# Graph network on one core: three node rounds with the left rows second, the first gathers and edge tiles inside the node stage, biases as bf16 parts, zeros in the pass's last steps

**Profiler page.** One profiled execution on the slowest core, in us unless ns is written; L12 is line 12 of the kernel. 1 busy time (PEld: TensorE's weight loads), 2 busy tenths in 40 slices (PEclk: granted clock), 3 DMA queues, 4 the chain that ended last, 5 costly groups with the idle time before them and its releaser, 6 DMA issues. The chain is left out here.

```text
span 1503.0 us, 33209 instructions
## 1 busy us (share of the span) xinstructions
PE 1174.6 (78%) x8732; PEld 1053.9 (70%) x8741; DVE 1020.5 (68%) x2378; ACT 829.1 (55%) x2241; POOL 954.7 (64%) x947
## 2 busy tenths in 40 slices
PE   5886768978988878876996778878888878888660
PEld 3866757867877877866764668877777777778650
DVE  6332246656656565656754688899889889888956
ACT  4865526535534555545345656666666666656415
POOL 1777777776766767740003777777777777777604
PEclk9998879999989999989998999999999999989855
DMA  3433255445545545543002433333333333333101
GB/s 96 118 111 95 77 172 169 146 144 156 170 128 158 158 140 167 175 122 95 0 27 83 128 100 98 101 98 96 98 98 102 104 95 97 101 93 91 31 1 43
DMA packets 177436, 160.95 MB, mean 107 GB/s; under 512 B 23336, under 2 KB 145022, under 8 KB 177260
## 3 DMA queue, kind: packets, MB, share of 16 engines
q1 hardware_dynamic: 148076, 100.82, 23.5%
q0 software_dynamic: 29184, 58.01, 12.8%
HBM read 127.10 MB, written 34.39 MB: 107 GB/s over the span
## 5 line engine op out<-in xcount | busy, mean ns | idle before, releaser
L1209 POOL DMA_INDIRECT xl<-xl_rows,src_idx x456 | 465.3, 1020 | 284.7 <-POOLq L952 146.0
L398 POOL DMA_INDIRECT sorted_rows<-row,place_idx x456 | 461.5, 1012 | 195.6 <-issue 171.3
L483 ACT COPY row<-ps_x 125x512 f32<-125x512 f32 x114 | 66.8, 586 | 263.7 <-PE ps_x L858 250.1
L1485 PE MATMUL ps_cs<-w_e,attr_t 128*125 128x128 f32 x912 | 186.2, 288 | 3.4 <-DVE work_c L1399 3.4
L1486 PE MATMUL ps_cs<-src_sum,onehot_ct 128*125 x912 | 185.4, 287 | 0.0
L858 PE MATMUL ps_x<-x_nodes,onehot_t 128*125 x912 | 131.8, 290 | 30.6 <-issue 30.5
L663 DVE SCALAR_TENSOR_TENSOR onehot_s<-column,pair_bucket,row_in 128x128 f32<-128x128 f32 x488 | 139.0, 346 | 23.3 <-DMA row_in<-sorted_rows 11.8
L1485 PEld LDWEIGHTS ps_cs<-w_e,attr_t 128*125 128x125 f32 x912 | 148.0, 203 | 3.8 <-issue 3.8
L858 PEld LDWEIGHTS ps_x<-x_nodes,onehot_t 128*125 128x125 f32 x912 | 118.0, 199 | 45.8 <-issue 45.4
L1223 ACT ACTIVATE apart<-column,dst_lo 125x128 f32<-125x128 f32 x456 | 145.5, 395 | 4.6 <-PEq L952 4.6
L813 PE MATMUL ps_g<-row_in,onehot_s 128*128 x976 | 139.7, 289 | 9.8 <-DVE onehot_s L663 9.8
(11 more groups left out here) (322 smaller groups left out, 2280.1 us busy)
## 6 DMA issues: line engine op xcount, KB each, us to landing
row_in<-sorted_rows SPq DMA_DIRECT2D x135, 264.0 KB, 3.9
attr<-in_ea SPq DMA_DIRECT2D x456, 62.5 KB
attr_c<-in_ea SPq DMA_DIRECT2D x456, 62.5 KB
sorted_rows<-row,place_idx POOLq DMA_INDIRECT x456
xl<-xl_rows,src_idx POOLq DMA_INDIRECT x456, 3.5
xl_rows<-x_nodes SPq DMA_DIRECT2D x5, 320.0 KB, 2.5
out<-x SPq DMA_DIRECT2D x4, 320.0 KB
sorted_rows<-x SPq DMA_DIRECT2D x5, 66.0 KB, 2.0
```

Of the source, the lines that this page charges most:

```text
L398: pool.indirect_dma_start(out=m.sorted_rows.rearrange("p k w -> (p k) w"), out_offset=bass.IndirectOffsetOnAxis(ap=m.place_idx[:, k:k + 1] ...
L1209: pool.indirect_dma_start(out=xl[off % RING][:, u, :], out_offset=None, in_=m.xl_rows, in_offset=bass.IndirectOffsetOnAxis(ap=m.src_idx[:, ...
L1485: pe.matmul(out, attr_t[off % 2][:, u, :], m.w_e[:], start=True, stop=False)
```

**Timings so far.**

| what | us |
|---|---|
| runs: median of 3 | 1499.04 |
| profiled execution, its own time | 1505.04 |
| its span, first to last instruction | 1503.0 |
| PE busy, share of the span | 1174.6 (78%) |
| DVE busy | 1020.5 (68%) |
| GpSimd (POOL) busy | 954.7 (64%) |
| ScalarE (ACT) busy | 829.1 (55%) |
| mean granted TensorE clock | 0.915 of full |
| `layer0`: from to | 0 to 713.9 |
| `nodes` | 713.9 to 806.9 |
| `attend` | 806.9 to 1464.2 |
| `finish` | 1464.2 to 1503.0 |
| SP issues the last small row at | 16.78 |
| its first edge tile | 26.35 |
| PE's first tile of the loop | 36.39 |
| median us from issue to landing, `xl_rows` write / gather | 2.5 / 3.5 |

**Computes.**

```python
# layer 0
agg = segment_sum(x[dst], src) / (deg[:, None] + 1e-6)      # deg: edges per source
x = layernorm(x + relu(concat([x, agg]) @ W0 + b0))
# layer 1, 4 heads of 32
loop_attr = segment_sum(edge_attr, dst) / max(cnt, 1)        # one loop edge per node
x_l, x_r = x @ W_l + b_l, x @ W_r + b_r
s = leaky_relu(x_l[src] + x_r[dst] + ea @ W_e, 0.2)          # edges and loops
alpha = softmax over the edges of a destination of sum_c(s * att)
out = segment_sum(x_l[src] * alpha, dst) + bias
x = layernorm(x + out)
```

**Modification.** In `layer0` the three biases b0, b_l and b_r are loaded three times each, to partitions 0, 1 and 2 of `rows3` (nine small transfers instead of three; 17 instead of 11 in all), and DVE splits them at step 92 into three bf16 parts, one to a partition (`split_rows`). In `nodes` a bias is now one bf16 product of three rows of ones with the three parts. The two rounds become three of 25 places: layer 0, then the left rows alone, then the right rows with the edge part. The transposed x1 is kept for the third round in the memory of `message_sum`. The division of `attr_sum` goes from DVE to the scale of ScalarE's last copy. DVE adds `bias` to x1 here, in five chunks. SP loads the first six blocks' edge tiles at the start of the stage, and GpSimd gathers the first five blocks (EARLY = 5) once the left table is written. `attend` starts its loads at block 6 and its gathers at block 5. In its steps from 114 on PE runs four products of zeros in bf16 (512 columns), from step 117 on one.

```diff
@@ layer0
+            def split_rows():
+                flat = m.rows3[:].rearrange("k r d -> k (r d)")
+                high, rest = (m.parts3[:].rearrange("k r d -> k (r d)"), spare[0:3, ROWW:ROWW + 3 * P])
+                out = spare[0:3, ROWW + 3 * P:ROWW + 6 * P]
+                dve.wait_ge(weights_in, 16 * 17)
+                link(dve.tensor_copy(high, flat))
+                step.inc(dve.tensor_scalar(out, high, m.ident[0:3, 0:1], None, ALU.mult))
+                link(dve.tensor_tensor(rest, flat, high, ALU.subtract))
+                link(dve.tensor_copy(high, rest))
+                link(dve.scalar_tensor_tensor(out, high, m.ident[0:3, 1:2], out, ALU.mult, ALU.add))
+                link(dve.tensor_tensor(rest, rest, high, ALU.subtract))
+                link(dve.tensor_copy(high, rest))
+                link(dve.scalar_tensor_tensor(m.bias3[:], high, m.ident[0:3, 2:3], out, ALU.mult, ALU.add))
...
+                if j == FIRST_AT + 8:
+                    split_rows()
@@ nodes, DVE
-            for which, sums, mean in ((0, m.src_sum, src_mean), (1, m.attr_sum, attr_mean)):
-                for c in range(NCH):
...
+            dve.wait_ge(att_ready, 1)
+            step.inc(dve.tensor_copy(m.att[:], ps_att[:, 0:D]))
+            link(dve.tensor_copy(m.bias[:], ps_att[:, D:2 * D]))
+            for c in range(NCH):
+                dve.wait_ge(turned, NT + (c + 1) * CH)
+                step.inc(dve.tensor_tensor(m.x1[:, chunk(c), :], m.x1[:, chunk(c), :], repeat(m.bias[:], 1, CH), ALU.add))
@@ nodes, ScalarE
+                elif which == 1:
+                    act.copy(x1_t[:, n, :], ps_t[k % 3][:, 0:P]).then_inc(copied, 1)
+                else:
+                    if n >= 4:
+                        act.wait_ge(product, k - 3)
+                    act.copy(mean_t[k % 4][:], ps_t[k % 3][:, 0:P]).then_inc(copied, 1)
...
+                if which == 1:
+                    act.copy(m.x[:, n, :], part[:, 0:D]).then_inc(stored, 1)
+                else:
+                    act.copy(m.src_sum[:, n, 0:D], part[:, 0:D])
+                    act.activation(square[:, n, :], part[:, D:2 * D], ACT.Identity,
+                                   scale=degree[:, 1, n:n + 1]).then_inc(stored, 1)
@@ nodes, SP and GpSimd
+            for b in range(B):
+                tiles = numbers(nc, sp, m.tile_i, b * U, U, g.T - 1)
+                for u in range(U):
+                    sp.dma_start(m.attr[b][:, u, :], a["ea"][bass.ds(tiles[u] * g.TE, g.TE), :]).then_inc(
+                        m.attr_in[b], 16)
...
+            pool.wait_ge(table_out, 16 * NCH)
+            for j in range(EARLY):
+                for u in range(U):
+                    k = j * U + u
+                    pool.indirect_dma_start(
+                        out=m.xl[j][:, u, :], out_offset=None, in_=m.xl_rows,
+                        in_offset=bass.IndirectOffsetOnAxis(ap=m.src_idx[:, k:k + 1], axis=0)).then_inc(m.xl_in[j], 16)
@@ nodes, PE
-                    pe.matmul(out[:, 0:D], ones, m.rows[0:1, 0, :], start=False, stop=True).then_inc(product, 1)
...
-                    pe.matmul(out[:, 0:2 * D], left[:, 0, :], m.w_lr[:].rearrange("p c d -> p (c d)"),
-                              start=True, stop=False)
...
+                    pe.matmul(out[:, 0:D], x1_t[:, n, :], m.w_lr[:, which - 1, :], start=True, stop=False)
+                mm = pe.matmul(out[:, 0:D], m.ones3[:], bias, start=False, stop=True)
+                if which == 2:
+                    mm = pe.matmul(out[:, D:2 * D], mean_t[k % 4][:], m.w_e[:], start=True, stop=True)
+                mm.then_inc(product, 1)
@@ attend
-            pool.tensor_tensor(m.x1[:], m.x1[:], repeat(m.bias[:], 1, g.NT), ALU.add)
...
+                if off >= NB:
+                    pe.wait_ge(z_ready, NB)
+                    for n in range(4 if off < NB + 3 else 1):
+                        pe.matmul(ps_s[off % 2][:], m.zeros[:, 0:P], m.zeros[:], start=True, stop=True)
```

More of the change, by code:

```diff
@@ L37 @@
 B2 = 8
+RING = 2 * B
+EARLY = 5
 BIG = 2.0 ** 100
@@ L338, in _ @@
                 (m.w_lr[:, 0, :], a["W_l"]), (m.w_lr[:, 1, :], a["W_r"]), (m.w_e[:], a["W_e"]),
[L339 to L343, removed]
+                (m.rows[0:1, 0, :], a["att"].rearrange("h c -> (h c)").unsqueeze(0)),
+                (m.rows[0:1, 1, :], a["bias"].unsqueeze(0)),
+            ) + tuple((m.rows3[k:k + 1, r, :], a[name].unsqueeze(0)) for r, name in enumerate(("b0", "b_l", "b_r"))
+                      for k in range(3)):
                 sp.dma_start(dst, src).then_inc(weights_in, 16)
@@ L959, in nodes @@
         pair_t = [sb(f"pair_t{b}", [P, 2, P]) for b in range(4)]
+        mean_t = [sb(f"mean_t{b}", [P, P]) for b in range(4)]
+        x1_t = m.message_sum[:].rearrange("p n w -> p (n w)")[:, 0:NT * P].rearrange("p (n d) -> p n d", d=P)
         square = sb("square", [P, NT, D])
@@ L1085, in multiply @@
                         pe.wait_ge(stored, k - 2 - NT)
-                out, ones, left = ps[k % 3], m.ones_row[:], pair_t[k % 4]
-                if k < NT:
+                out = ps[k % 3]
+                left = pair_t[k % 4]
+                bias = m.bias3[:, which * D:(which + 1) * D]
+                if which == 0:
                     pe.matmul(out[:, 0:D], left[:, 0, :], m.w0[:, 0, :], start=True, stop=False)
                     pe.matmul(out[:, 0:D], left[:, 1, :], m.w0[:, 1, :], start=False, stop=False)
-                    pe.matmul(out[:, 0:D], ones, m.rows[0:1, 0, :], start=False, stop=True).then_inc(product, 1)
                 else:
-                    pe.matmul(out[:, 0:2 * D], left[:, 0, :], m.w_lr[:].rearrange("p c d -> p (c d)"),
-                              start=True, stop=False)
-                    pe.matmul(out[:, 0:2 * D], ones, m.rows[0:1, 1:3, :].rearrange("p c d -> p (c d)"),
-                              start=False, stop=True)
-                    pe.matmul(out[:, 2 * D:3 * D], left[:, 1, :], m.w_e[:], start=True, stop=True).then_inc(product, 1)
-            for k in range(PLACES + LAG):
+                    pe.matmul(out[:, 0:D], x1_t[:, n, :], m.w_lr[:, which - 1, :], start=True, stop=False)
[3 more added lines that the diff above has]
+                mm.then_inc(product, 1)
+            for k in range(UNITS + LAG):
                 pe.matmul(ps_spare[:], m.zeros[:, 0:P], m.zeros[:], start=True, stop=True)
-                if k < PLACES:
+                if k < UNITS:
                     turn(k)
@@ L1121, in sem @@
             return ctx.enter_context(nc.semaphore(name))
[L1123 to L1124 removed]
+        attr, xl, attr_in, xl_in = m.attr, m.xl, m.attr_in, m.xl_in
         onehot = [sb(f"onehot_c{b}", [TE, U, P]) for b in range(RING)]
@@ L1188, in one_step @@
             def one_step(i, off):
-                if off >= NB:
+                if not B <= off < NB:
                     return
@@ L1202, in one_step @@
             def one_step(i, off):
-                if off >= NB:
+                if not EARLY <= off < NB:
                     return
```

96 lines of the change are left out of this document (54 added, 42 removed).

**Forecast.** DVE was taken to bound the body, PE the node stage, and a PE-DVE loop at half clock the end. Terms 1.6 - 11.6 - 5.8 - 7 + 0 = -22.8 us took the median 1499.04 to 1476.2, range 1459 to 1488.

**Outcome.** New time over old: 0.9867, so faster.

The kernel before took 1498.1 us beside it (median of 4 runs, 1496.1 to 1503.3), the changed one 1480.4 (median of 4, 1476.9 to 1481.4). The ratio is 0.9867, 95% interval 0.9837 to 0.9896: faster, by under 2% but clear of noise, by 17.7 us as the medians have it and 20 by the ratio. The forecast was 1476.2 and a gain of 22.8; 1480.4 lies in its range. The profiled execution of the changed kernel took 1481.07 us, its span 1479.0: 24.0 less than the one before. That difference flatters the change: the profiled execution of the kernel before lies 7 us above its median, that of the changed kernel 0.7 above its own.

A forecast was written before the change was run, and what follows sets the result against it.

The forecast's parts named there:

- The node stage: Three rounds on PE: later rounds +5.0, round one -3.4, together +1.6 us (bounds -13 and +3.4).
- the toll out: PE's time lost after each bias product in the node stage, beyond the passes: taken as 0.20 us.
- The rival "no toll": Node stage: no toll at the three-row bf16 bias, places 1.02, 0.70 and 1.01, stage -13.0, total 1461.6; chance 0.18.
- The gathers: Start of the pass: early tiles and gathers spare the first steps their waits, -11.6 us (bounds -8 and -16).
- The first sums: Start of the pass: first sum 2 us sooner, then steps of 3.15 without gather waits, -8.1 us.
- The -1.5 for the groups after them: Next two groups of the pass: a few sums stood within 1 us of their gather's landing, -1.5 us.
- Takes no time of its own: Node stage: 20 early gathers of 1.25 us end at 802, before the stage does (808), at no cost.
- The bias addition: End of the pass: taken off GpSimd, it no longer holds a DVE message, 6.46 to 0.68, -5.8 us.
- The last steps: End of the pass: products of zeros bring PE's full clock, five steps 6.3 and more; -7 us taken.
- 3 more: Steps with the carry chain near the pass's end: some 3 us saved beside the 6.3 of five steps.
- The first stage: Small transfers, a memset and about 3.9 us of DVE splitting at step 92: 0, bounds 0 and +4.
- the sign of being wrong: First stage: a longer gap of GpSimd near 552 would show the forecast wrong.

The follow-up runs named there:

- e2: Changed kernel with the biases again as one f32 row against a row of ones in all three rounds: 1492.1 us, ratio 0.9942.
- e1: Changed kernel with the bias operands spread over all 128 partitions, 125 rows of zeros under the three parts: 1469.8 us, ratio 0.9786.
- e10: Changed kernel with GpSimd adding the bias to two arrays after its last gather, in place of DVE's five additions: 1491.2 us, ratio 0.9942.
- e4: Changed kernel with the bias addition to x1 back on GpSimd after its last gather, DVE's five chunk additions gone: 1483.2 us, ratio 0.9877.
- e9: Kernel before with only the bias addition to x1 moved from GpSimd's end to five DVE chunks in the node stage: 1504.3 us, ratio 1.0042.
- e5: Changed kernel without the products of zeros in the pass's steps from 114 on: 1483.5 us, ratio 0.9891.
- e6: Changed kernel with eight more products of zeros in step 116 and four instead of one in step 117: 1475.1 us, ratio 0.9833.
- e7: Changed kernel with bias operands over 128 partitions, the additional zeros of the carry step and EARLY = 4: 1461.3 us, ratio 0.9752.
- e12: e7 with the node stage's zeros ahead of only every second place in the two later rounds: 1464.6 us, ratio 0.9748.
- e11: e7 with no early gathers (EARLY = 0): 1471.3 us, ratio 0.9807.

**Why the prediction was right, and where it was not.**

- **The node stage, forecast +1.6, was -2.95.** The mechanism held: a toll at every few-row product, in all 75 places. The size of the toll out was off. I had taken 0.20 from the f32 row as nearest; at three bf16 rows it is 0.10. PE's last product starts 3.5 earlier in the stage than before, 5 less than forecast: up to the first transpose of the left round -5.7 (31.65 us against 37.32) where -3.4 was forecast, and from there on +2.2 where +5.0 was. The 50 later places alone would have given 5.0, but PE also waits 1.00 and 0.98 us for DVE and ScalarE at the step into the left round. Behind it the early gathers put the pass's start some 0.6 later than DVE's end would have. e2 shows the toll that I had used, 0.19, at the f32 row, and e1 that it can be zero. The rival's places (1.02, 0.70, 1.01) still held 0.10 for a step from f32 to bf16; e1's 0.94, 0.61 and 0.88 have none at the bias. The rival "no toll" was wrong for this kernel, but right as to what could be had; the Trainium skill (TensorEngine Tiling (Array Packing), Key Properties) has the drain at a change of mode, with which e1 agrees, and from it follows the question that I did not ask: is there a bias that keeps the mode?
- **The gathers, forecast -11.6, were -8.6.** The first sums were right (-10.0 at the seventh sum against -10.1). The -1.5 for the groups after them was +1.3 in these two executions; bodies of the same instructions differ by more, so neither sign is shown. "Takes no time of its own" did not quite hold: 19 spacings of the gathers are 1.38 us each (773.35 to 799.49) and not 1.25, and the stage ends with them, 0.6 late.
- **The bias addition, forecast -5.8, was -5.8 in the trace.** e10 and the message in e4 bear it out, e4's time alone does not. What the forecast did not say is that it rests on the order of the rounds (e9).
- **The last steps, forecast -7, were -6.0**, of which e5 gives 5.0 to the zeros. The last five steps ran at full clock but stand 2.3 to 2.5 apart and not 2.1, which gives 4.9 and not 6.3: the working left out the two handovers, 0.06 from DVE's addition to PE and 0.15 back. Of the "3 more" from the carry chain's steps 1.1 came, 0.9 of it without the zeros (e5), since PE idles 2.13 us there and the clock is low for ten. e6 shows that 2.2 more could be had.
- **The first stage, forecast 0.** -0.6 in the profiles. Its end lies between 705.0 and 714.3 over all 14 executions, so the end doesn't show a cost of a few us. The trace shows more at the place itself: the splitting takes DVE from 545.27 to 549.18, the 3.9 us forecast, and GpSimd's wait near 552, where a longer one was to be the sign of being wrong, is 0.56 us; before it was 0.80. Its transfers around the splitting start at 546.54 and 552.12, before at 547.20 and 552.93: GpSimd lost nothing there. No run leaves the splitting out.

The sum of the forecast, -22.8, and of the traces, -24.0, agree by luck: the stage came out 4.6 better than forecast and the other terms together 3.4 worse. The timed gain, 17.7 to 20, is 3 to 5 short of the forecast; the traces can't say where, as the one profiled execution of the kernel before was 7 us slower than its median. The near total hides mis-sized steps: the toll out of the bias, the body and the last steps.

**What to carry to other kernels.**

Before a toll is counted and split over more products, ask for the product that pays none: a bias over all 128 partitions, zeros under its three rows, cost nothing that the traces show and gave 8.4 us by them and 12 by the timing, where the whole change gave 20. When a step is moved in an in-order stream, look at what is queued behind its wait: the same five additions were worth -5.8 in one order of rounds, by the trace, and +6 in another. And let work that is put early be no longer than the stage that hides it: the fifth block of early gathers cost 0.6 us at most at a stage of 90 us and 4.8 where the stage could be 78.

**What the runs showed of the hardware.**

- The time lost at a product with few rows between 128-row products depends on its kind: 0.10 in and 0.10 out for three bf16 rows, 0.10 in and 0.19 out for one f32 row, none for 128 bf16 rows between f32 ones (e1: 0.23 in, of which 0.22 are passes, and 0.05 out). All of this at a granted clock of 1.00.
- A stage with gathers at its end was left 2.5 to 2.7 us after GpSimd was done with the last of them: 800.77 to 803.40, 791.17 to 793.83 in e1, 785.15 to 787.79 in e7, 789.80 to 792.28 in e12. Without them it was left 0.30 after DVE's last operation: 806.65 to 806.95 before, 791.94 to 792.24 in e11.
- With one bf16 product of 512 columns of zeros in each of the last steps the clock came back from 0.50 to 1.00 at about 1428.6 and stayed there (PE is busy 2.59 of 4 us from 1432 to 1436); without it (e5) the same loop stayed at 0.50.
- A DVE operation with two SBUF inputs waited for both of two GpSimd operations that stood back to back, not for one: 13.50 us for 6.97 and 6.92 (e10, once). The Trainium skill (SBUF — State Buffer, SBUF: two separate sides) describes the pair as an exclusive lock that is held for a whole instruction; each of the two additions agrees with it; the DVE operation, waiting since 1386.80, did not get the pair between them.
